# Two queues for the probabilities' transfers, weight loads ahead of the values' transfers, and another order of swaps and output sums

**Profile.** How to read it: one execution, slowest core, us unless ns; L and a number is a source line. 1 busy time by engine, 2 the same in 40 slices (tenths; PEclk the granted TensorE clock), 3 DMA queues, 4 the chain that set the end, 5 groups by cost and what they waited for, 6 DMA issues and landing times.

```text
span 1301.0 us, 22452 instructions
## 1 busy us (share of the span) xinstructions
PE 1195.5 (92%) x7600; PEld 956.0 (73%) x7600; DVE 917.1 (70%) x1777; ACT 428.1 (33%) x671; POOL 467.5 (36%) x278
## 2 busy tenths in 40 slices
PE   5689899999999999989999999999999999998998
PEld 4567777777777777777777777777777777777887
DVE  7777676666766666777877666677666667786664
ACT  4423333333333323344333323233333333431111
POOL 5343433434342424355343324252343334321000
PEclk9799999999999999999999999999999999999999
DMA  7332222112222222222222222222211222220101
GB/s 244 101 93 52 51 48 65 35 48 65 49 63 49 64 50 67 67 68 78 64 65 50 64 50 67 50 50 50 65 47 35 63 49 64 65 58 13 41 33 49
DMA packets 185245, 79.66 MB, mean 61 GB/s; under 512 B 168432, under 2 KB 168560, under 8 KB 185072
## 3 DMA queue, kind: packets, MB, share of 16 engines
q1 hardware_dynamic: 183968, 76.37, 22.1%
q0 software_dynamic: 768, 2.10, 0.5%
q10 hardware_dynamic: 464, 0.60, 0.1%
HBM read 55.92 MB, written 4.19 MB: 46 GB/s over the span
## 4 chain that ended last, share of the span: by engine, by line
issue 42%; PE 26%; POOL 19%; DVE 6%; SPq 4%; DMA 2%; ACT 2%; POOLq 0%; DVEq 0%; ACTq 0%
POOL swapped L486 11%; PE y_ps L1118 4%; POOL wq_lo L450 4%; PE y_ps L1120 3%; PE y_ps L1119 3%; POOL wo_lo L450 3%; PE proj_ps L1118 3%; PE proj_ps L1120 3%; PE proj_ps L1119 3%; SPq L336 2%; PE attn_ps L1362 2%; PE soft_ps L1300 2%; SPq L331 2%; DMA raw<-wq_dram 1%; PE attn_ps L1134 1%
## 5 line engine op out<-in xcount | busy, mean ns | idle before, releaser
L486 POOL TENSOR_TENSOR swapped<-swapped,sin_t 128x512 f32<-128x512 f32 x160 | 234.1, 1464 | 577.8 <-ACT swapped L621 576.2
L1118 PE MATMUL y_ps<-wo_hi,o_hi 128*128 128x512 f32 x512 | 208.3, 407 | 32.8 <-DVE resid L860 30.5
L1118 PE MATMUL proj_ps<-x_hi,wq_hi 128*128 128x512 f32 x512 | 207.6, 405 | 0.0
L702 ACT CAST o_hi<-attn_ps 128x512 fp32r<-128x512 f32 x128 | 68.7, 589 | 415.1 <-PE attn_ps L1362 415.1
L1120 PE MATMUL y_ps<-wo_hi,o_lo 128*128 128x512 f32 x512 | 203.5, 397 | 0.0
L1119 PE MATMUL y_ps<-wo_lo,o_hi 128*128 128x512 f32 x512 | 203.4, 397 | 0.0
L1119 PE MATMUL proj_ps<-x_lo,wq_hi 128*128 128x512 f32 x512 | 200.3, 391 | 0.0
L1120 PE MATMUL proj_ps<-x_hi,wq_lo 128*128 128x512 f32 x512 | 200.1, 391 | 0.0
L1118 PEld LDWEIGHTS y_ps<-wo_hi,o_hi 128*128 128x128 f32 x512 | 98.4, 192 | 69.9 <-DVE resid L860 38.2
L954 DVE TENSOR_TENSOR soft<-soft_ps,mask_bias 128x512 f32<-128x512 f32 x64 | 44.3, 692 | 146.8 <-PE soft_ps L1300 146.5
L814 DVE TENSOR_TENSOR proj_ps<-proj_ps,cos_t 128x512 f32<-128x512 f32 x160 | 111.2, 695 | 47.5 <-ACT swapped L621 45.5
(11 more groups left out here) (125 smaller groups left out, 1940.8 us busy)
## 6 DMA issues: line engine op xcount, KB each, us to landing
raw<-wo_dram SPq DMA_DIRECT2D x32, 512.0 KB, 3.4
raw<-wq_dram SPq DMA_DIRECT2D x30, 512.0 KB, 4.2
prob_t<-straight SPq DMA_DIRECT2D x768, 16.0 KB
raw<-wkv_dram SPq DMA_DIRECT2D x15, 512.0 KB, 3.5
v_tok<-straight SPq DMA_DIRECT2D x384, 16.0 KB
raw<-ctx_t_dram SPq DMA_DIRECT2D x8, 512.0 KB, 5.7
out_dram<-q_rot SPq DMA_DIRECT2D x16, 256.0 KB, 2.0
resid<-x_dram SPq DMA_DIRECT2D x4, 512.0 KB, 8.9
```

Source lines behind the costliest of these rows:

```text
L486: nc.gpsimd.tensor_tensor(swapped[:, u % 2, :], swapped[:, u % 2, :], sin_t[:, g * GROUP:(g + 1) * GROUP], ALU.mult).then_inc(sin_done, 1)
L702: nc.scalar.copy(o_hi_v[pair][:, b], attn_v[b]).then_inc(o_hi_ready, 1)
L1118: nc.tensor.matmul(ps, l_hi, r_hi, start=begin and i == 0, stop=False)
```

**Starting point.**

| what | before |
|---|---|
| time, median of 2 runs | 1299.23 us (1299.14 to 1299.32) |
| time of the profiled execution | 1302.85 us |
| its span | 1301.0 us |
| TensorE, matmuls busy | 1195.5 us (92%) |
| VectorE busy | 917.1 us (70%) |
| GpSimd busy | 467.5 us (36%) |
| ScalarE busy | 428.1 us (33%) |
| mean granted TensorE clock, of full speed | 0.985 |
| starts of two full matmuls in a row at full speed | 0.23 us apart (366.94, 367.17 us) |
| transfer of a block of 16 KB | 768 for the probabilities, 384 for the values |

**Computes.**

```python
q = layernorm(x) @ Wq          # 32 heads of 128, x is 2048 x 512 (32 sequences of 64)
k, v = ctx @ Wk, ctx @ Wv      # 8 heads; each serves 4 query heads
q = q * cos + rotate_half(q) * sin
k = k * cos + rotate_half(k) * sin
scores = q @ k.T / sqrt(128)   # inside each sequence, masked
attn = softmax(scores) @ v
x = x + tanh(g_xattn) * (attn @ Wo)
```

**Change tried.**

- Of the twelve transfers of the probabilities, SyncE begins the first seven and ScalarE the other five, behind its swap of the tick's second unit.
- SyncE puts the loads of the key and value weights and of the first query weights ahead of the values' transfers of the second group, and the load of the second output weights ahead of those of the first group.
- ScalarE splits the first query weights behind the swap of the second unit and no longer ahead of it, GpSimd behind its product by the sine; in the second tick ScalarE swaps the key ahead of the second output weights.
- VectorE takes each of the first two output sums ahead of the product by the cosine that stood before it, and turns the values ahead of the sum of the rotated key.

```diff
@@ -28,6 +28,7 @@
 BLOCK = 32
 QUADS = P // BLOCK
 MOVED = QUADS * (QUADS - 1) * 16
+FROM_SP = 7
 PAIRS = H // KVH // 2
 TICKS = PAIRS * GROUPS
 EXPERTS, RANK, TOP_K, ROUTER = 64, 8, 16, 16
@@ -327,7 +328,7 @@
             def move_probs(n):
                 sp.wait_ge(probs_turned, n + 1)
                 sp.wait_ge(attn_done, n)
-                for q, k in pairs_of_quads:
+                for q, k in pairs_of_quads[:FROM_SP]:
                     sp.dma_start(prob_block(k, q), from_quad(0, q, k)).then_inc(probs_moved, 16)
 
             def move_values(it, g):
@@ -345,18 +346,18 @@
                 sp.wait_ge(wq_lo_ready[1], it + 1)
                 load_wq(1, g_next)
                 move_probs(tick0 + 1)
-                move_values(it, 1)
                 sp.wait_ge(wo_lo_ready[0], it + 1)
                 load_wkv(g_next)
                 sp.wait_ge(wo_lo_ready[1], it + 1)
                 load_wq(0, g_next)
+                move_values(it, 1)
                 move_probs(tick0 + 2)
                 sp.wait_ge(wkv_lo_ready, it + 2)
                 load_wo(0, g_next)
                 move_probs(tick0 + 3)
-                move_values(it + 1, 0)
                 sp.wait_ge(wq_lo_ready[0], it + 2)
                 load_wo(1, g_next)
+                move_values(it + 1, 0)
 
             def closing_iteration(it, h):
                 ending = h == HALVES
@@ -500,8 +501,6 @@
                         times_sin(units[0], owner)
                     if s == 1:
                         wo_part(0, it + 1)
-                    if s == 2 and not ending:
-                        wq_part(0, it + 2)
                     if s == 2 and ending:
                         router_part()
                     if s == 3 and not ending:
@@ -514,6 +513,7 @@
                     if s == 1:
                         wo_part(1, it + 1)
                     if s == 2 and not ending:
+                        wq_part(0, it + 2)
                         wkv_part(it + 2)
                     if moments_of is not None and s >= 2:
                         inverse_root(2 * moments_of + s - 2)
@@ -620,6 +620,12 @@
                 nc.scalar.copy(swapped[0:D // 2, u % 2, :], ps[D // 2:D, :])
                 nc.scalar.copy(swapped[D // 2:D, u % 2, :], ps[0:D // 2, :]).then_inc(swap_done, 1)
 
+            def move_probs(n):
+                act.wait_ge(probs_turned, n + 1)
+                act.wait_ge(attn_done, n)
+                for q, k in pairs_of_quads[FROM_SP:]:
+                    act.dma_start(prob_block(k, q), from_quad(0, q, k)).then_inc(probs_moved, 16)
+
             def copy_route(k):
                 act.wait_ge(route_done, k + 1)
                 nc.scalar.copy(route, proj_ps[2][0:ROUTER, :]).then_inc(route_copied, 1)
@@ -658,6 +662,11 @@
                         turned_hi(1, 1)
                     if not last:
                         swap(units[1], owner)
+                    move_probs(tick0 + s)
+                    if s == 2 and not ending:
+                        wq_part(0, it + 2)
+                    if s == 1:
+                        swap(units[2], owner)
                     tables = None
                     if closing and s == 2 and not ending:
                         tables = 0
@@ -674,8 +683,6 @@
                     if closing and s == 1:
                         piece_part(h, 1)
                     if s == 3 and not last:
-                        swap(units[2], owner)
-                    if s == 1:
                         swap(units[2], owner)
                     turning = None
                     if closing and s >= 1:
@@ -974,15 +981,15 @@
                         normalise(1, 3)
                         token_lo(1, 0)
                         token_lo(1, 1)
-                    if not last:
-                        times_cos(units[0], owner)
                     if outputs:
                         add_output(done_half, done_it, done_g, 0)
                     if not last:
+                        times_cos(units[0], owner)
                         add_rotated(units[0], owner)
-                        times_cos(units[1], owner)
                     if outputs:
                         add_output(done_half, done_it, done_g, 1)
+                    if not last:
+                        times_cos(units[1], owner)
                     if not last:
                         add_rotated(units[1], owner)
                     tables = closing and s == 2 and not ending or first and half == 1 and s == 0
@@ -991,8 +998,8 @@
                         token_lo(turning[0], turning[1] + 1)
                     if pair == 1 and not last:
                         times_cos(units[2], owner)
+                        turn_values(units[3], owner)
                         add_rotated(units[2], owner)
-                        turn_values(units[3], owner)
                     if outputs:
                         add_output(done_half, done_it, done_g, 2)
                         if tables:
```

**Estimate beforehand.** TensorE was taken to bound the kernel, busy 1195.5 of 1301 us; from 1299 us, 27 for sums, 5 for slow clock and 18 for blocks came off, 3 for the late key went on: 1252 us, range 1234 to 1282 us.

**Effect.** Change in run time: -5.7%.

The changed kernel takes 1225.39 us (1224.45 to 1226.33) against 1299.23 us: ratio 0.9432, 95% interval 0.9391 to 0.9472, or 73.8 us less. The forecast was 1252 us with a range from 1234 us, so the gain lies beyond the fast end of the range.

A forecast was written before the change was run, and what follows sets the result against it.

The forecast's parts named there:

- 27 us from the wait for the output sums: TensorE's waits in the loops until an output sum empties its bank: loads, swap and sum first win 27 of 30.5 us.
- 18 us from the wait for the blocks: TensorE's waits in the loops until the probabilities' blocks land: splitting the twelve transfers' issue wins 18 of 32.4 us.
- The cost of a stop: TensorE's two waits in the loops: gains taken from listed idle time, 32.4 and 30.5 us, plus 5 us for slow matmuls.
- 5 us for the slow clock: Matmuls behind the output sum's wait start 0.43 instead of 0.23 us apart; 5 us won over the loops, a rough estimate.
- 3 us charged for a key that ScalarE's issues make late: Five issues keep ScalarE from the third swap for 3.2 us; rotated key ready just before the next scores; 3 us charged.
- The other side, issues on ScalarE dearer or served late: Third swap holds scores up over 1 us in each of 64 ticks, ending near 1310 us; slower by over 2% given 0.05.

**Why the gain was larger than forecast.**

**The main cause.** In a tick, a quarter of a loop iteration, TensorE's next scores wait for the product of probabilities and values, and that product for twelve small transfers of the probabilities' blocks. With all twelve begun from one queue, no tick can be shorter than about 17.1 us: scores, softmax and turning take 6.9 us, the issue 7.67 us, the last landing 1.4 us, the product 1.1 us. Seven transfers from SyncE take 4.45 us, while ScalarE begins the other five in 3.3 us beside them, and the ticks fall to 16.0 to 16.5 us. That is TensorE's own work: from 140 to 500 us it is busy for 359.25 of 360 us. With the whole change but all twelve transfers on one queue the ratio was 0.9833, against 0.9432 for the full change: 4.0 points of the 5.7 need the second queue.

**The second queue pays only with the new order.** Alone it made the kernel 2.1% slower (ratio 1.0209). ScalarE sat 7.93 us until the query weights had landed, and both its swap and its five transfers stood behind that; TensorE waited 4.36 us for an output sum in the third tick, which grew from 18.3 to 22.5 us. With either the loads ahead of the values' transfers or the cast behind the swap the third tick is 16.4 us, and the ratio 0.9587 or 0.9553.

**The output sums ahead of the products by the cosine** make up a part of what is left to 0.9432. TensorE's listed waits for them are 17.3 and 17.8 us in those two kernels and 6.8 us in the full change. Beside these there are stops too short for the list, as in the kernel before, where the first matmul of an output bank starts 0.49 us behind the last one and the next 0.34 us behind it:

```profile
296.47 0.39 PE L1120 MATMUL y_ps<-wo_hi,o_lo 128*128 128x512 f32 x1
296.96 0.50 PE L1118 MATMUL y_ps<-wo_hi,o_hi 128*128 128x512 f32 x1
297.30 0.40 PE L1119 MATMUL y_ps<-wo_lo,o_hi 128*128 128x512 f32 x1
```

and in the full change, at the same matmuls, 0.23 us each time:

```profile
276.57 0.39 PE L1127 MATMUL y_ps<-wo_hi,o_lo 128*128 128x512 f32 x1
276.79 0.39 PE L1125 MATMUL y_ps<-wo_hi,o_hi 128*128 128x512 f32 x1
277.02 0.39 PE L1126 MATMUL y_ps<-wo_lo,o_hi 128*128 128x512 f32 x1
```

The four kernels with the products first have 25 to 27 such places, two in each steady iteration, the four with the sums first one each. VectorE's new order was not taken out of the full change by itself, so that its share there is argued from these counts.

The forecast was 1299 - 27 - 5 - 18 + 3 = 1252 us. Two steps of it failed: the wait for the blocks was given 18 us and gave back some 33 us net, and the time that stops cost beyond the idle time listed was put at nothing, where it came to some 16 us. Step by step:

- *27 us from the wait for the output sums.* Near in size: 30.5 to 6.8 us, 23.7 us. The chain behind it was right too (values' transfers, late load, late cast and swap, product ahead of the sum). But the step took that gain to stand by itself. With the sums' order alone the wait fell to 2.9 us, and the time by 1.7% only, 21.7 us with the clock's share in it, as the wait for the blocks grew from 32.4 to 52.5 us in its place.
- *18 us from the wait for the blocks.* This is the term that was mis-sized most. The profile had 32.4 us under the transfers and 10.9 us under "issue" ahead of the same product, 43.3 us in all, and only 2.1 us are left under these names. But some 8 us came back under other names: in each of the four kernels with two queues TensorE waits 4.4 us for the tokens' low parts ahead of the first such product (7.2 us for the blocks before) and 3.6 us for the outputs' low parts near the end, in the three kernels with one queue at neither place; so about 33 us are the net of it. The forecast left the "issue" row out and took little more than half of the other, though with 3.2 us less of issue no wait of the loop, 1.0 us at most, could remain.
- *The cost of a stop.* The forecast priced a stop by its listed idle time. In an iteration without slow matmuls the four ticks shrank by 4.8 us (69.6 to 64.8), while their four rows of idle time held 3.6 us (0.68, 1.57, 0.59 and 0.74). Of the other 1.2 us, 0.7 us were the two short stops for a sum that no row lists, 0.37 us each, and 0.5 us the matmuls around the four listed stops, 0.12 us each. Over the whole execution this is an estimate from the two traces laid side by side, matmul by matmul: of the 78.4 us between their spans, about 54 us are listed idle time, 8 us matmuls around the listed stops, 8 us the short stops in 22 places, and 8 us half speed.
- *5 us for the slow clock.* Right in kind, low in size. The matmuls that start 0.43 us apart instead of 0.23, 1.2 GHz instead of 2.4, fell from 56 to 19, and 37 times 0.20 us is 7.4 us. With the second queue alone the granted clock was 0.969 and 20 stretches were slow. The Trainium skill, TensorE: Matmul & The Clock Gate, on the HAM clock gate, says that the clock passes between 1.2 and 2.4 GHz by how busy the array has been; the two distances of 0.43 and 0.23 us agree with these two levels.
- *3 us charged for a key that ScalarE's issues make late.* Right in size by luck: TensorE waits 3.2 us for the rotated key, in 2 places, one near the end of each half, where the forecast had the key ready only just in time in every iteration. The third swap does start only after the five issues (2.50 us of idle ahead of it). But none of the four kernels with ScalarE's issues and VectorE's old order of the key and the values has that wait, and the full change with one queue has 1.4 us of it, so that the issues alone do not make it.
- *The other side, issues on ScalarE dearer or served late.* It did not come: five issues take 3.3 us, 0.65 us each, as SyncE's 0.64, and land after 1.9 us. Yet a slower time was near, in a way that the forecast did not name: with the second queue alone ScalarE's transfers stood behind its wait for the weights, and the kernel took 2.1% longer.

The Trainium skill, DMA: Bandwidth & Descriptors, on issuing engines that are not separate queues, says that starting transfers from several engines saves only the sequencer's time to begin them, which is usually small beside the transfer. For one transfer this case agrees, with 0.64 us of issue and 1.8 us from issue to landing; but the issues stand one behind another and the landings overlap, so that for twelve the issue was the larger part, 7.67 us before the last landing of 1.4 us.

**What to carry to other kernels.**

Where small transfers lie on a loop that closes through TensorE, add up the loop (compute, issue of all transfers, landing) and compare it with the engine's own work: the longer of the two is the tick, and fixing any other wait only moves idle time there. Before transfers go to a second engine's queue, look at everything which that engine may wait for ahead of them, above all a load; the same split gave a ratio of 1.0209 behind such a wait and of 0.9553 or 0.9587 without it. Count all waits in front of the same instruction, under whatever name they end, and look for stops too short to be listed: where the same matmul of each iteration starts later than its neighbours do, it adds up.

**What the runs showed of the hardware that was not expected.**

- ScalarE's queue begins a transfer before the copies ahead of it in program order have run: in the changed kernel the copy of the swap's second half started at 355.12 us, the first transfer behind it was issued at 354.72 us. ScalarE's own next copy then did stand for 2.50 us, until all five were issued. A wait does hold the transfers back: with the second queue alone ScalarE's first was issued at 302.65 us, after a wait of 7.93 us for the weights that ended at 302.40 us.
- Matmuls fell to 0.43 us apart, half speed, behind stops as short as 1.81 and 1.82 us (at 371.43 and 944.32 us of the kernel before), while a stop of 1.75 us at 512.53 us was followed by none. The length of the stop alone does not decide it: with two queues and the sums first TensorE stopped for 3.24 us at 297.11 us, and four more times for 3.2 to 3.4 us between 160 and 434 us, and the granted clock was 1.00 from 90 to 500 us.
- Making three ticks shorter lengthened the remaining one by 4 us (18.3 to 22.5 us with the second queue alone), as the load that it needed began 8.9 instead of 6.2 us after the scores.
